# Five buffers of q and k in the last attention, x loaded later, low relative part in ring order

## What was changed

Layer D gets five buffers of q and k instead of four, and its norm, projection and token units move by up to three units. In all attentions the load of the image after next no longer stands right behind the store of x, but three units later; the norm starts one unit later in A and C. In VectorE's program the relative unit of C now stands ahead of the maximum of the scores of the same unit, as in the order in which the ring hands out its slots. Elsewhere `NBUF` becomes `nbuf = NBUF[L]`.

```diff
@@ -21,7 +21,7 @@
 NT = N // P
 HF = 512
 NHF = N // HF
-NBUF = 4
+NBUF = {"A": 4, "C": 4, "D": 5}
 HC = NH // NC
 QR = 3 * HD
 
...
@@ -50,7 +50,7 @@
 MAX_IN = {"A": 16 * MB, "C": 16 * MB, "D": 16 * MR}
 OUT_IN = 16 * 2 * NHF
 BACK_IN = 16 * HC
-ROWS_IN = 16 * 2 * NBUF
+ROWS_IN = 16 * 2 * NBUF["D"]
 BIG = -2.0 ** 100
 FR = P // W
 
...
@@ -168,7 +168,7 @@
         self.pt = sem(f"{L}_pt")
         self.pt_used = sem(f"{L}_pt_used")
         self.stored = [sem(f"{L}_stored{i}") for i in range(2)]
-        self.heads = [sem(f"{L}_heads{i}") for i in range(NBUF)]
+        self.heads = [sem(f"{L}_heads{i}") for i in range(NBUF[L])]
 
 
 class ScanSignals:
...
@@ -308,11 +308,11 @@
                 m.sin = sb(rope, "sin", [CP, N])
                 m.rs = sb(rope, "rs", [CP, N])
             with ExitStack() as relative:
-                m.rq = [sb(relative, f"rq{i}", [P, N], F32R) for i in range(NBUF)]
+                m.rq = [sb(relative, f"rq{i}", [P, N], F32R) for i in range(NBUF["C"])]
 
         with ExitStack() as near:
-            m.qs = [sb(near, f"qs{i}", [DR + MR, N], F32R) for i in range(NBUF)]
-            m.ks = [sb(near, f"ks{i}", [DR + MR, N], F32R) for i in range(NBUF)]
+            m.qs = [sb(near, f"qs{i}", [DR + MR, N], F32R) for i in range(NBUF["D"])]
+            m.ks = [sb(near, f"ks{i}", [DR + MR, N], F32R) for i in range(NBUF["D"])]
             m.hi = [sb(near, f"hi{i}", [CP, N], F32R) for i in range(2)]
             m.lo = [sb(near, f"lo{i}", [CP, N], F32R) for i in range(2)]
 
...
@@ -448,9 +448,9 @@
 JOBS = [(0, 0), (1, 0), (0, 1), (1, 1)]
 VTILES = 4
 
-AHEAD = {"A": dict(norm=42, jobs=(48, 52, 60, 64), tokens=(54, 57)),
-         "C": dict(norm=42, jobs=(48, 52, 58, 62), tokens=(54, 56)),
-         "D": dict(norm=27, jobs=(32, 35, 38, 41), tokens=(34, 37))}
+AHEAD = {"A": dict(norm=43, jobs=(48, 52, 60, 64), tokens=(54, 57)),
+         "C": dict(norm=43, jobs=(48, 52, 58, 62), tokens=(54, 56)),
+         "D": dict(norm=29, jobs=(34, 36, 39, 41), tokens=(37, 40))}
 JOB_LAGS = {"A": dict(job=0, raw=0, rot=2, turn=2, cosine=2, sum=4, top=5, rest=6, mid=7, low=8, part=9),
             "C": dict(job=0, top=0, rest=0, mid=1, low=2, part=3),
             "D": dict(job=0, top=0, low=0, part=1)}
...
@@ -491,6 +491,8 @@
         for c in range(NC):
             put(size * (img + 1) + behind["proj"] + 2 * c, "proj", img, c)
         put(size * (img + 1) + behind["proj"] + 3, "leave", img)
+        if img + 2 < B:
+            put(size * (img + 1) + behind["proj"] + 6, "enter", img + 2)
     return plan
 
 
...
@@ -987,6 +989,8 @@
                 low(img, i)
             if kind == "proj":
                 residual(img, i)
+        for h, axis in relatives(L, n):
+            relative(h, axis)
         if 0 <= n < total:
             scores(n)
         for kind, img, i in plan.get(n, []):
...
@@ -1008,8 +1012,6 @@
                 low(img, i)
             if kind == "reciprocal":
                 reciprocal(img, i)
-        for h, axis in relatives(L, n):
-            relative(h, axis)
         if maxima_ready(L, n):
             negated(n // steps - 1)
         g = n - lead
...
@@ -1087,7 +1089,7 @@
 
     def load(h, jobs):
 
-        u, row = h % NBUF, h % NH * HD
+        u, row = h % nbuf, h % NH * HD
         for i in range(2):
             sp.wait_ge(s.stored[i], JOB_OUT[L] * (jobs // 2))
         if L == "D":
...
@@ -1143,16 +1145,16 @@
                 part(img, i)
                 jobs += 1
                 if img == 0 and i == 1:
-                    for h in range(NBUF):
+                    for h in range(nbuf):
                         load(h, jobs)
             if kind == "leave":
                 store_image(sp, m, L, img, x_to)
-                if img + 2 < B:
-                    load_image(sp, m, L, img + 2, x_from)
+            if kind == "enter":
+                load_image(sp, m, L, img, x_from)
         h, left = divmod(n - lead, steps)
-        if left == 0 and 1 <= h and h - 1 + NBUF < NH * B:
+        if left == 0 and 1 <= h and h - 1 + nbuf < NH * B:
             sp.wait_ge(s.st_ps, steps * h)
-            load(h - 1 + NBUF, jobs)
+            load(h - 1 + nbuf, jobs)
         if maxima_ready(L, n):
             maxima(n // steps - 1)
         if left == 2 and 1 <= h <= NH * B:
```

More of the change, by code:

```diff
@@ L301, in allocate @@
         with ExitStack() as wide:
-            m.qb = [sb(wide, f"qb{i}", [BR + MB, N], BF16) for i in range(NBUF)]
-            m.kb = [sb(wide, f"kb{i}", [BR + MB, N], BF16) for i in range(NBUF)]
+            m.qb = [sb(wide, f"qb{i}", [BR + MB, N], BF16) for i in range(NBUF["A"])]
+            m.kb = [sb(wide, f"kb{i}", [BR + MB, N], BF16) for i in range(NBUF["A"])]
             m.part = [sb(wide, f"part{i}", [CP, 3, N], BF16) for i in range(2)]
@@ L554, in attn_tensor @@
     keys, queries = spans(L)
-    steps, total, lead = STEPS[L], per_image(L) * B, LEAD[L]
+    steps, total, lead, nbuf = STEPS[L], per_image(L) * B, LEAD[L], NBUF[L]
     images, heads = B * ATTN.index(L), NH * B * ATTN.index(L)
@@ L636, in arrived @@
     def arrived(h):
-        pe.wait_ge(s.heads[h % NBUF], HEAD_IN[L] * (h // NBUF + 1))
+        pe.wait_ge(s.heads[h % nbuf], HEAD_IN[L] * (h // nbuf + 1))
     def relative(h, axis):
@@ L645, in relative @@
         table = (m.relh, m.relw)[axis]
-        qb = m.qb[h % NBUF]
+        qb = m.qb[h % nbuf]
         for r in range(H):
@@ L655, in scores @@
         out = claim(("scores", n))
-        u = h % NBUF
+        u = h % nbuf
         if i == 0:
@@ L812, in relative @@
         act.wait_ge(s.rq_ps, 2 * h + axis + 1)
-        nc.scalar.activation(m.rq[h % NBUF][axis * H:(axis + 1) * H, :].rearrange("p (r c) -> p r c", r=H),
+        nc.scalar.activation(m.rq[h % nbuf][axis * H:(axis + 1) * H, :].rearrange("p (r c) -> p r c", r=H),
                              by_image(m.ring[0:H, slot[("relative", h, axis)], :], axis), ACT.Copy).then_inc(s.rq_hi, 1)
@@ L866, in attn_vector @@
     if L != "D":
-        for u in range(NBUF):
+        for u in range(nbuf):
             nc.vector.memset(m.kb[u][BR:BR + MB, :], 1.0)
@@ L911, in relative @@
         dve.wait_ge(s.rq_hi, 2 * h + axis + 1)
-        rq = m.rq[h % NBUF]
+        rq = m.rq[h % nbuf]
         hi = rq[axis * H:(axis + 1) * H, :].bitcast(F32).rearrange("p (r c) -> p r c", r=H)
```

## What the kernel has to compute

```python
x = x + _L0_conv_ref(_gn(x), ...)   # A: softmax(q k) v, all 1024 keys
x = x + _L1_conv_ref(_gn(x), ...)   # B: selective scan
x = x + _L2_conv_ref(_gn(x), ...)   # C:
    rel_h = jnp.einsum('bnhwc,hkc->bnhwk', qr, Rh)
    rel_w = jnp.einsum('bnhwc,wkc->bnhwk', qr, Rw)
    bias = (rel_h[..., :, None] + rel_w[..., None, :]).reshape(b, NH, h * w, h * w)
    attn = jnp.einsum('bnqd,bnkd->bnqk', q, k) * scale + bias
x = x + _L3_conv_ref(_gn(x), ...)   # D: 7x7 neighbourhood of each token
```

## Baseline

| | us | TensorE busy | granted TensorE clock |
|---|---|---|---|
| median of 3 runs | 8465.7 (8448.35 to 8469.85) | | |
| profiled execution, its own time | 8455.57 | | |
| its span | 8453.8 | 6972.0 | 0.881 |
| stretch 100 to 1700 (in A) | 1600 | 1459.75 | 0.97 |
| stretch 1950 to 4000 (in B) | 2050 | 1511.69 | 0.80 |
| stretch 5100 to 7100 (in C) | 2000 | 1850.93 | 0.93 |
| stretch 7500 to 8400 (in D) | 900 | 707.85 | 0.87 |

### Profiler output for the unedited kernel

How to read it: one execution, slowest core, us unless ns; L and a number is a source line. 1 busy time by engine, 2 the same in 40 slices (tenths; PEclk the granted TensorE clock), 3 DMA queues, 4 the chain that set the end, 5 groups by cost and what they waited for, 6 DMA issues and landing times. The chain is left out here.

```text
span 8453.8 us, 86923 instructions
## 1 busy us (share of the span) xinstructions
PE 6972.0 (82%) x32664; PEld 2808.4 (33%) x32664; DVE 5331.0 (63%) x5598; ACT 3277.9 (39%) x3610; POOL 1333.7 (16%) x804
## 2 busy tenths in 40 slices
PE   5999999967777777667778999999999998778777
PEld 1222222222333223223324444443434443333333
DVE  5787777857777768667675555555555554444444
ACT  2555555632322333223323444434444344233333
POOL 0100111023334334334340000000000000000001
PEclk9999999978878778778788999999999999888888
DMA  2111111100000000000001111110110100322222
GB/s 66 52 50 53 52 52 51 47 15 8 0 8 0 8 8 0 8 8 0 4 11 33 30 37 28 31 34 25 37 29 29 39 24 18 87 74 78 69 70 63
DMA packets 151280, 282.87 MB, mean 33 GB/s; under 512 B 46858, under 2 KB 52226, under 8 KB 150862
## 3 DMA queue, kind: packets, MB, share of 16 engines
q1 hardware_dynamic: 140110, 257.24, 10.4%
q0 software_dynamic: 10752, 20.08, 0.9%
HBM read 165.34 MB, written 89.79 MB: 30 GB/s over the span
## 5 line engine op out<-in xcount | busy, mean ns | idle before, releaser
L930 DVE TENSOR_REDUCE mx<-ring 128x1 f32<-128x1024 f32 (+1 forms) x1920 | 2176.6, 1139 | 1579.6 <-PE ring L675 981.7
L826 ACT ACTIVATE pt<-ring 128x1024 f32<-128x1024 f32 (+1 forms) x1920 | 1866.9, 980 | 2464.7 <-PE ring L701 1272.2
L672 PE MATMUL ring<-kb,qb 96*128 96x512 bf16 x3072 | 1108.9, 402 | 192.2 <-DVE rq L915 113.7
L1532 POOL TENSOR_TENSOR hc<-hs,crep 128x1024 f32<-128x1024 f32 x384 | 979.6, 2551 | 1676.2 <-DVE hs L1488 1582.8
L725 PE MATMUL px<-pt,vo 128*32 128x512 f32 (+3 forms) x8064 | 1227.4, 598 | 7.6 <-ACT pt L826 7.5
L699 PE MATMUL ring<-qb,kb 99*128 99x512 bf16 x3072 | 1103.9, 401 | 24.5 <-DVE mx L930 10.8
L1227 PE MATMUL ring<-duh,spread 96*128 96x512 f32 x1536 | 651.5, 538 | 352.8 <-DVE hs L1477 220.0
L1488 DVE TENSOR_TENSOR_SCAN hs<-ring,hs 128x1024 f32<-128x1024 f32 x384 | 874.5, 2277 | 2.0 <-ACT ring L1375 2.0
L675 PE MATMUL ring<-hot,rq 128*128 128x512 f32 x1536 | 853.6, 615 | 0.0
L701 PE MATMUL ring<-rq,hot 128*128 128x512 f32 x1536 | 849.6, 612 | 0.0
L1375 ACT ACTIVATE ring<-ring,arow 128x1024 f32<-128x1024 f32 x384 | 415.9, 1083 | 950.2 <-PE ring L1216 950.2
(11 more groups left out here) (172 smaller groups left out, 6497.3 us busy)
## 6 DMA issues: line engine op xcount, KB each, us to landing
qk_parts<-part SPq DMA_DIRECT2D x192, 192.0 KB, 2.4
qb<-qk_parts SPq DMA_DIRECT2D x192, 96.0 KB
kb<-qk_parts SPq DMA_DIRECT2D x192, 96.0 KB
ocm<-os SPq DMA_DIRECT2D x576, 32.0 KB
rb<-reciprocals POOLq DMA_DIRECT2D x288, 64.0 KB, 2.8
qb<-qk_parts SPq DMA_DIRECT2D x192, 64.0 KB
kb<-qk_parts SPq DMA_DIRECT2D x192, 64.0 KB
qk_split<-hi SPq DMA_DIRECT2D x32, 384.0 KB, 3.4
```

The costliest lines, as they stand in the source:

```text
L672: last = nc.tensor.matmul(out[:, half], m.qb[u][0:BR, q], m.kb[u][0:BR, half], start=True, stop=L == "A")
L826: nc.scalar.activation(pt, ps, ACT.Exp, scale=1.0 if L == "C" else HD ** -0.5).then_inc(s.pt, 1)
L930: nc.vector.tensor_reduce(out, ps, AX.X, ALU.max).then_inc(s.mx_used, 1)
L1532: nc.gpsimd.tensor_tensor(m.hc[i % HCS][:], m.hs[i % HSS][:], m.crep[k % 2][:], ALU.mult).then_inc(s.hc, 1)
```

## On the chip

New time over old: 0.964, so faster.

The changed kernel takes 8151.17 us (8145.44 to 8154.59, 4 runs) against 8457.26 us before (8448.35 to 8469.85, 4 runs): a ratio of 0.964, 95% interval 0.9628 to 0.9652. The forecast was 8070 us with a range of 7940 to 8190.

What follows compares the result with a forecast made beforehand. TensorE was taken to set the pace in C and D, its gaps being what can be won: 8465.7 - 150 (C) - 180 (D) - 65 (clock) = 8070 us, 8 times in 10 between 7940 and 8190.

Steps and rivals of the forecast that it cites:

- Idle time in C: Layer C: TensorE's two gaps a head before the low part shrink, about 1.8 us a head, 150 us over C.
- Clock: Layers C and D: shorter gaps leave fewer stretches at half clock, an estimated 65 us less.
- D, forecast 180 us less: Layer D: a fifth buffer starts each load one head earlier; nearly all 182.6 us of waiting for k goes, 180 us.
- Nearly all of it should go: Layer D: of TensorE's 182.6 us wait for a head's k, 180 us was counted as gain.
- DMA engines being only a quarter busy: Layer D: DMA engines are only a quarter busy, stated beside the 180 us gain; no size of its own.
- The later load of x frees SyncE: Layer D: the load of x no longer holds SyncE up while the store of x lands; within the 180 us.
- A unchanged: Layer A, like B, stays as it is; nothing for it in the sum.
- The way to the other side: Layers C and D: fuller use lowers the clock to B's 0.80, giving 3047 and 1167 us, 8656 in all; slower: 0.02.

## Looking back

### Why the prediction was right in its total and wrong in its parts

The forecast was 8070 us (7940 to 8190), measured 8151.17. The main cause of the measured 306 us is one move in VectorE's program for layer C: the low part of the relative terms is taken before the maximum of the same unit. Alone, it brought the kernel from 8462.85 to 8159.7 us, a ratio of 0.9638, against 0.964 for the whole change. The rest nets to about nothing: D gained 37 us, a norm that starts one unit later cost 29 us in A, and C took 15 us more than with the move alone.

- **Idle time in C, forecast 150 us less: right.** The argument was that TensorE waits for the low part, which VectorE takes 1.23 us late, and that of a 1.64 us gap 0.4 us would stay. The trace after has that gap at 0.41 us, 66 times, and C is 133.8 us less idle; with the move alone it was 148.6 us less.
- **Clock, forecast 65 us for C and D together: the mechanism right, the size too small.** Matmuls of C are busy 156.9 us less at a granted clock of 0.99 instead of 0.92; D gives 4.2 us. It came with VectorE's new order alone, and with the old order put back in every second head about half of it went again (83.7 us, clock 0.95). So the short gaps cost as much again in slow matmuls as in waiting: with the move alone the 96 heads of C, some 29 us each, lost 1.5 us each of idle and 1.6 us of busy time. The Trainium skill, "TensorE: Matmul & The Clock Gate", section "A second HAM failure mode: psum-queue depth-cycling", describes a kernel whose short idle times between groups of matmuls, as it cycles through PSUM, make the clock swing between its two levels; the runs agree, with 0.92 with the gaps in every head, 0.95 in every second, 0.99 without.
- **D, forecast 180 us less because the fifth buffer ends the wait for k: this step failed.** "Nearly all of it should go" was true of the wait and not of the time. Of 182.6 us of waiting for k 6.0 were left, and 144.1 us came of waiting for the copy that SyncE makes of each head's negated row maxima (8 KB) into the last rows of q; D gained 37.4 us, 33.2 of them idle time. In the other two kernels with five buffers and the same program for D it was idle for the same time within 3 us. With all of the change but the fifth buffer, and the copy issued ahead of the load, TensorE waited 272.3 us for k, so it is the fifth buffer that ends that wait; what the moved units and the later load of x add was not taken apart. The forecast priced one wait and did not ask which event was next due: the copy was issued behind the load of a later head and landed 5.9 us after its issue and 8.7 us after the maxima were ready; the next head's maxima wait for that landing, while a head at full clock takes 6.6 us. With the copy issued ahead of the load TensorE's wait for it fell to 16.8 us and the kernel to 8096.48 us. Even then D was at 1155 us, 98 less than before and not 180, because further waits came up: VectorE stood 51.4 us before x, and TensorE behind VectorE. The forecast also counted on DMA engines being only a quarter busy. While that copy was under way the share was also only 0.22 to 0.29; it says nothing of how long a small copy waits behind a large one.
- **The later load of x frees SyncE, forecast as a part of the 180 us: true, and worth nothing that could be measured.** SyncE no longer waits some 25 us for stores of x. In the kernel with the maxima's copy ahead of the load of q and k, putting the load back moved the time by 2.7 us: VectorE's wait for x went and the same order of time came back as waits for the maxima.
- **A unchanged, forecast: wrong by 29.2 us.** The norm starts one unit later, the projections that need it do not, and TensorE waits 18.1 us for it in A. With A's norm back by that unit the kernel took 8123.94 us instead of 8151.17, and A 1754.3 instead of 1781.7. The edit was in the diff and was put at nothing without a reason. C has the same edit, and there TensorE waits 16.5 us for the norm.
- **The way to the other side, a clock that falls in C and D to the 0.80 of B as TensorE gets fuller, did not come.** It went the other way. The Trainium skill, "TensorE: Matmul & The Clock Gate", section "Part 1: The HAM clock gate", says that the clock is throttled by default and that activity releases it; the trace agrees, with 0.99 at 96% busy in C and 0.79 at 73% in B.

So the total, 81 us too low, fell into the range by luck, as errors partly cancelled: some 96 us too little for the clock, against 147 us too much for D's idle time and 16 for C's, and the 29 us of A were missed besides. What stays open is how low D can get; after three waits taken away or moved, TensorE is still idle 205 of 1140 us there, and no run took away more than two at a time.

### What to carry to other kernels

Where engines share a ring of buffers, let each engine release them in the order in which they are claimed: one instruction taken 1.2 us late, twice in each head, cost 303 us here, half of it as a lower clock of TensorE. Before a wait of a stage is booked as gain, list what else must land before the same instruction, in particular small copies that stand behind large loads in one queue, and price only down to the next one. A change of one unit in a schedule needs its own line in the sum.

### What the runs showed of the hardware that was not expected

- Gaps of 0.56 and 1.64 us cost clock, but not in each head that has them. One head of the kernel before has the 1.64 us ahead of its matmul at 5518.39, and the other gap here:

```profile
5512.84 1.97 PE L649 MATMUL ring<-qb,relw 96*32 96x32 bf16 x32 [0.56 <-DVE rq L915]
```

  Nearly every head has a gap at both places (79 and 84 waits in the 96 heads of C), and taking them away brought the clock of C from 0.92 to 0.99. Yet this head, in the second row below, ran at 1.00, while an earlier head, in the first row, fell to half clock for 6 us after its 0.56 us gap and the relative unit behind it. What decides which head falls stays open. In the kernel before (stretch and length, busy us and instructions by engine, granted clock, DMA share, GB/s):

```profile
5438.00:5444.00 6.00, 5.19 (x17) 1.54 (x16) 3.67 (x3) 1.15 (x2) 0.00 (x0) 0.50 0.13 45
...
5510.00:5520.00 10.00, 7.81 (x66) 3.77 (x64) 5.37 (x5) 3.37 (x4) 0.00 (x0) 1.00 0.13 39
```

  and in the changed kernel over 300 us:

```profile
5400.00:5700.00 300.00, 291.96 (x1991) 132.22 (x1990) 183.04 (x214) 136.67 (x144) 11.66 (x16) 0.99 0.12 35
```

- A copy of 8 KB in all (two of 4 KB) took 5.9 us to land behind a load of 384 KB issued just before it by the same engine, and at most 4.2 us when it was issued ahead of that load. The Trainium skill, "DMA: Bandwidth & Descriptors", section "Queues, rings and completion order", has it that on each DMA engine the descriptors of a ring are consumed in order; the traces fit this. Issuing the copy first, which also starts its issue up to 1.4 us sooner, took away 127 of 144 us of waiting for it.
- The same program for D took 1187, 1216 and 1219 us in three kernels, more of a spread than the runs of the whole kernel before have (8448 to 8470 us). The waits are not what varies: TensorE waits 144.7, 144.1 and 145.0 us for the copy and is idle 255, 258 and 257 us in all. Its busy time does, 932, 958 and 962 us at a granted clock of 0.89, 0.87 and 0.87. Why the clock differs stays open.
